# Writing out all twenty turns of a software pipeline instead of looping over nine of them

### What is the reference?

```python
def attn(x, Wc_down, Wq_up, Wkv_up, Wc_proj):
    latent = x @ Wc_down                       # 128 -> 64
    q = (latent @ Wq_up).reshape(B, T, 16, 8)
    kv = latent @ Wkv_up
    k, v = kv[..., :8], kv[..., 8:]
    att = jnp.einsum('bthd,bsd->bhts', q, k) / np.sqrt(8)
    att = jax.nn.softmax(jnp.where(causal, att, -jnp.inf), axis=-1)
    return jnp.einsum('bhts,bsd->bthd', att, v).reshape(B, T, C) @ Wc_proj

def ffn(x, ternary_weight, bias, act_scale):
    scale = jnp.maximum(act_scale, 1e-05)
    x_dq = jnp.clip(jnp.round(x / scale), -127, 127) * scale
    return jnp.einsum('bsi,oi->bso', x_dq, ternary_weight - 1.0) + bias

x = x + attn(layernorm(x), ...)
x = x + ffn(layernorm(x), ...)
```

### Which lines change?

Every engine's stream is now made by one plain loop in the program generator over all turns, so that turns 3 to 11 are written out too. The turn number is then a constant everywhere: the loop instruction, the computed wait values and the increments of `apart` are gone from these turns. The work, its order on each engine and the buffers are the same.

```diff
         def run_turns(eng, turn):
-            for it in range(FIRST_TURN, STEADY[0]):
-                turn(it, it % RING)
-            with eng.Fori(0, (STEADY[1] - STEADY[0]) // RING) as i:
-                for u in range(RING):
-                    turn(i * RING + (STEADY[0] + u), (STEADY[0] + u) % RING)
-            for it in range(STEADY[1], LAST_TURN):
+            for it in range(FIRST_TURN, LAST_TURN):
                 turn(it, it % RING)
```

### What does the profiler show before the change?

How to read it: one execution, slowest core, us unless ns; L and a number is a source line. 1 busy time by engine, 2 the same in 40 slices (tenths; PEclk the granted TensorE clock), 3 DMA queues, 4 the chain that set the end, 5 groups by cost and what they waited for, 6 DMA issues and landing times.

```text
span 697.3 us, 16263 instructions
## 1 busy us (share of the span) xinstructions
PE 602.0 (86%) x4808; PEld 326.0 (47%) x4808; DVE 494.3 (71%) x1245; ACT 444.7 (64%) x894; POOL 468.5 (67%) x657
## 2 busy tenths in 40 slices
PE   1458999898997999998898989899999999998851
PEld 1224455555454555555454545455555555454330
DVE  3157867787786778787687878787979887888122
ACT  2202767776757677776568677777768686767641
POOL 7421766768687576768576776767687876757642
PEclk9995999999999999999999999999999999999985
DMA  7323040404122141404112131404131212200100
GB/s 158 86 60 103 7 124 3 128 18 111 36 67 78 20 115 22 122 20 116 34 50 80 32 114 23 124 17 116 30 101 45 71 55 48 73 17 17 33 16 15
DMA packets 83914, 43.72 MB, mean 63 GB/s; under 512 B 30672, under 2 KB 83728, under 8 KB 83728
## 3 DMA queue, kind: packets, MB, share of 16 engines
q1 hardware_dynamic: 82752, 42.34, 23.3%
q10 hardware_dynamic: 1072, 0.27, 0.2%
HBM read 8.66 MB, written 4.19 MB: 18 GB/s over the span
## 4 chain that ended last, share of the span: by engine, by line
PE 41%; POOL 16%; ACT 15%; issue 11%; SPq 9%; DVE 4%; DMA 3%; ACTq 0%; POOLq 0%; DVEq 0%
PE pv_ps L402 13%; PE max_ps L427 10%; ACT probs L538 9%; POOL probs L815 7%; PE score_ps L380 6%; SPq L290 4%; DMA q_rows<-m_parts 3%; POOL ln L784 2%; ACT z L564 2%; SPq L318 2%; PE score_ps L383 2%; PE aux_ps L473 2%; PE aux_ps L462 2%; PE aux_ps L411 1%; PE score_ps L387 1%
## 5 line engine op out<-in xcount | busy, mean ns | idle before, releaser
L625 DVE TENSOR_REDUCE neg_max<-max_ps 128x1 f32<-128x352 f32 (+15 forms) x768 | 376.2, 525 | 139.8 <-PE max_ps L427 138.5
L538 ACT ACTIVATE probs<-score_ps 128x512 f32<-128x512 f32 x640 | 344.3, 605 | 88.6 <-PE score_ps L380 68.6
L815 POOL TENSOR_SCALAR_AFFINE_SELECT probs<-probs 128x512 f32<-128x512 f32 x256 | 280.1, 1107 | 152.3 <-ACT probs L538 152.0
L427 PE MATMUL max_ps<-k_max,q_rows 104*128 104x32 bf16 (+15 forms) x1024 | 244.9, 306 | 18.6 <-DVE neg_max L625 10.2
L427 PEld LDWEIGHTS max_ps<-k_max,q_rows 104*128 104x128 bf16 x1024 | 122.7, 149 | 139.8 <-DVE neg_max L625 81.8
L402 PE MATMUL pv_ps<-probs,v_ones 128*32 128x512 f32 (+3 forms) x2048 | 182.3, 452 | 6.4 <-POOL probs L815 2.9
L380 PE MATMUL score_ps<-q_rows,k_rows 107*128 107x512 bf16 x256 | 90.5, 396 | 22.3 <-ACT probs L538 17.7
L402 PEld LDWEIGHTS pv_ps<-probs,v_ones 128*32 128x32 f32 x2048 | 47.9, 110 | 73.7 <-issue 57.6
L383 PE MATMUL score_ps<-q_rows,k_rows 107*128 107x384 bf16 x256 | 77.8, 331 | 0.3 <-ACT probs L538 0.3
L564 ACT ACTIVATE z<-x,ln 128x128 f32<-128x128 f32 x64 | 26.4, 483 | 61.4 <-POOL ln L823 61.4
L384 PE MATMUL score_ps<-q_rows,k_rows 107*128 107x128 bf16 x256 | 56.1, 219 | 0.0
(11 more groups left out here) (86 smaller groups left out, 541.3 us busy)
## 6 DMA issues: line engine op xcount, KB each, us to landing
q_rows<-q SPq DMA_DIRECT2D x144, 128.0 KB
xa<-in_L_attn_x_dram SPq DMA_DIRECT2D x16, 256.0 KB, 4.6
xr<-in_L_attn_x_dram SPq DMA_DIRECT2D x64, 64.0 KB, 2.5
out_dram<-o_sb SPq DMA_DIRECT2D x64, 64.0 KB, 2.1
k_max<-kf SPq DMA_DIRECT2D x16, 144.0 KB
k_max<-kf SPq DMA_DIRECT2D x16, 108.0 KB
q_rows<-one_hot SPq DMA_DIRECT2D x3, 512.0 KB, 6.7
q_rows<-m_parts SPq DMA_DIRECT2D x96, 8.0 KB, 2.5
```

The lines of the kernel that those rows point to most:

```text
L427: s = pe.matmul(max_ps[:, k % 3, n * width:n * width + width], half[:, i:8 * T:NTILE], k_max[ring][0:K_MAX, n64, PAIR * second:PAIR * seco ...
L538: act.activation(probs[kind][:, 512 * n:512 * n + 512], score_ps[:, (ring + chunk) % 3], ACT.Exp, scale=SCALE).then_inc(exp_done, 1)
L625: dve.tensor_reduce(neg_max[:, p, tiles[0]:tiles[0] + n], src, AX_X, ALU.max, negate=True).then_inc(max_done, 1)
L815: pool.affine_select(out=v, in_=v, compare_op=ALU.is_ge, fill=0.0, base=0, pattern=[[0, 4], [1, TQ], [TQ, 8]], channel_multiplier=-1).then ...
```

### How long did it take before?

| | before |
|---|---|
| time, median of 3 runs (lowest to highest) | 699.42 us (697.46 to 699.68) |
| time of the profiled execution | 699.03 us |
| its span | 697.3 us |
| TensorE matmul busy | 602.0 us, 86% |
| VectorE busy | 494.3 us, 71% |
| GpSimd busy | 468.5 us, 67% |
| ScalarE busy | 444.7 us, 64% |
| mean granted TensorE clock | 0.957 |
| instruction fetches, two queues | 45 packets with 0.74 MB and 45 with 0.37 MB |
| chain that ended last, largest shares | TensorE 41%, GpSimd 16%, ScalarE 15%, issue 11% |

### Did it help?

Faster: a run takes 1.4% less time than it did.

With all turns written out the kernel takes 687.1 us (median of 6 runs, 684.83 to 689.33); the kernel before took 696.79 us beside it (6 runs, 694.72 to 699.68). The ratio is 0.9861, with a 95% interval of 0.9832 to 0.9891: 9.7 us less, between 7.6 and 11.7 us.

A forecast was written before the change was run, and what follows sets the result against it. The prediction took TensorE to bound the kernel in the changed turns. From 699.4 us it took 8.7 us for the two jumps and 1.0 us for the other looped turns, giving 689.7; it predicted 689.8 us, range 686.5 to 694.5.

The forecast's parts named there:

- The size of the jumps, 8.7 us: Turns 5 to 6 and 8 to 9: the two intervals with jumps, 84.0 us, less 2 x 37.65 us, give 8.7 us.
- What a jump consists of, idle time and then a lower clock: TensorE at the jump: 2.87 us standing still, then about 1.7 us lost to a 0.57 clock, together 4.6 us.
- Why it lies on the path: TensorE at the jump waits only for its own instructions; as bounding engine, its 4.6 us lies on the path.
- Computed waits and the slower looped turns, counted at 1 us: Six looped turns without jumps, 3.1 us above written-out pace: constant waits, fewer semaphore steps, maybe clock dips; 1 us counted.
- More code to fetch, no price expected: Six more written-out turns, fetched once: no price; slower case, each stalling like a jump, about 717 us (slower: chance 0.04).

### Why was the prediction right, and where its mechanism fell short?

The main cause of the gain is that the jumps of the engines back to the loop's head, two on each, are gone. A turn with a jump in it took 41.9 and 42.1 us and takes 37.7 us now: 8.6 of the 9.7 us measured. With the loop run twice in place of three times, so with one jump, the jump's turn took 42.1 us and the turn where the second had been 37.6 us. A taken jump as such is not the cause: with two tiny loops on TensorE added to the written-out kernel, one jump of a few instructions at each of the two places, the turns took 37.7 us and the kernel 688.33 us beside 697.49 us.

**The size of the jumps, 8.7 us: right.** It was read from the marker of the turns, as the two long intervals less two at the pace of the turns already written out. In a steady pipeline the intervals of one marker give the worth of such a disturbance before anything is built.

**What a jump consists of, idle time and then a lower clock: right, as two parts that do not always come together.** The written-out kernel has 0.19 us of idle time in place of 2.87 us at that point and a granted clock of 1.00 behind it in place of 0.57. With all engines but TensorE looping, the first jump's turn took 41.8 us, with a pause of TensorE of 2.58 us and the clock at 0.60 behind it, and the second's 39.9 us, with 2.22 us and the clock at 1.00. The pauses differ by 0.36 us of these 1.9 us, so a fall of the clock costs about 1.5 us; the forecast had about 1.7 us. In the kernel before, 2.87 + 1.5 us is close to the 4.2 us that the first jump cost.

**Why it lies on the path, "TensorE stands still with nothing to wait for but its own instructions": true of TensorE, but this step missed the other engines.** The forecast laid the cost on TensorE's own jump. With TensorE alone looping the two turns took 41.8 and 42.9 us and the kernel 696.53 us beside 697.49 us, so that jump is enough. It is not the only one that is. With TensorE alone written out and the others looping, the kernel still took 693.46 us beside 697.49 us, only 0.5% less; the two turns took 41.8 and 39.9 us, and TensorE waited 2.58 us for ScalarE's copy, itself 2.24 us late at ScalarE's own jump. With ScalarE alone looping the time was 692.11 us, and with VectorE, GpSimd and the DMA-issuing engine looping 694.59 us, both beside 696.87 us for the kernel before. Each of these stalls is enough to hold the pipeline, and since all engines jump at about the same moment, they overlap. Above the 75.4 us of the written-out kernel the two turns took 9.3 us more with TensorE's jumps, 5.8 us with ScalarE's and 5.7 us with those of the three others, 20.8 us in sum, and 8.6 us with all of them at once. The total of the forecast was right because the change took all jumps away; that it had to take them from every engine was not seen. Had it written out TensorE only, the same reasoning would have promised 8.7 us, and the run of that kernel gained under half of it (a ratio of 0.9952).

**Computed waits and the slower looped turns, counted at 1 us: the size came out near by luck, and the reason given is not the one that the profile shows.** The forecast had six looped turns 3.1 us above the pace of the two written-out ones behind the loop, thought that dips of the clock may be the cause, and counted 1 us as gain. Those six turns took 229.0 us before and 226.9 us after. Most of what lies above 37.7 us a turn is in two turns of 39.0 and 38.8 us (turn 4 to 5 and 9 to 10), in which the clock was 1.00 throughout; a turn with a dip in it (6 to 7) took 37.8 us. In the slow turns TensorE waits for the landing of the small rows of maxima, 1.1 and 0.9 us. These are lines of who waited for whom in turn 4 to 5 of the kernel before (us in total, times, longest), the stretch from turn 6 to 7 of the kernel before, and who waited for whom in turn 11 to 12 of the kernel after:

```profile
PE score_ps L380 <- DMA q_rows<-m_parts: 1.1, 1, 1.1
...
254.50:292.30 37.80, 37.02 (x303) 20.21 (x301) 30.33 (x78) 27.47 (x57) 28.46 (x41) 0.95 0.26 68
...
PE score_ps L375 <- DMA q_rows<-m_parts: 1.5, 1, 1.5
```

Such turns also stand in fully written-out code: 39.3 us from turn 11 to 12 in the kernel after, and, with two tiny loops on TensorE added to it, 38.9 us from turn 4 to 5 and 41.1 us from turn 11 to 12. The kernel after had its slow turn just behind the looped stretch, so from turn 3 to turn 13 the gain beyond the jumps was 0.4 us. The other looped turns took 37.8 us against 37.7 us. Where VectorE and GpSimd loop and TensorE doesn't, they mostly took 37.8 to 38.0 us, so the computed waits cost at most about 0.3 us a turn.

**More code to fetch, no price expected: right on the price, not on the amount.** The two intervals that had the jumps took 37.7 us, so nothing stalled on the longer code. And there was not more to fetch: the written-out kernel fetched less, 38 and 30 packets against 45 and 45.

**The stretches outside turns 3 to 11 were in no term.** In the two profiled executions they differ by 2.7 us ahead of turn 3, in favour of the written-out kernel, and by 1.7 us behind turn 11, against it, which is the slow turn from 11 to 12 just named; behind turn 13 both took 173.2 us. The marker of turn 3 stood between 132.7 and 135.8 us in all the kernels profiled, whatever looped, so I take this for scatter; it wasn't pinned down further. The predicted 689.8 us started from a median of 699.42 us, and the kernel before took 696.79 us over six runs: that, not the gain, is why it lies 2.7 us above the 687.1 us measured. The gain itself was forecast at 8.7 + 1.0 = 9.7 us and measured at 9.7 us, of which the jumps account for 8.6 us; that the rest agrees so closely is luck, as it is smaller than the uncertainty of the measured gain (7.6 to 11.7 us).

### What carries over to other kernels?

Where several engines run one software pipeline as a loop, the engines' pauses at a far jump back overlap instead of adding up, and their cost is gained back in full only when every engine that feeds the path is written out: writing out the busiest engine alone gave 0.5% here in place of 1.4%. Count the jumps and measure one of them as a turn with a jump less a turn without; here that is 4.2 to 4.5 us. Fewer jumps gain about in proportion: one jump in place of two, by writing out three more turns, gave a ratio of 0.9927, where none gave 0.9861.

### What did the runs show of the hardware?

A loop saved no fetching of instructions. TensorE's queue fetched 38 packets with 0.62 MB for 9616 matmuls and weight loads when written out, which is about 64 bytes for each one run; with one jump it was 42 packets, with two 45. On the other queue it was 30 packets with nothing looping, 38 with ScalarE, 37 with the three others and 45 with all four. So each pass of a looped body was brought in anew, and each jump made some fetches on top. At a jump to the head of the body TensorE stood still for 2.87 us in the kernel before and for 2.66 us when it looped alone, and ScalarE for 2.24 us with all but TensorE looping and 1.98 us when it looped alone, whereas on TensorE a jump back over a few instructions left no trace (0.18 us of idle time against 0.19 us without it). The Trainium skill says in "Runtime: NRT & Kernel Launch", section "Instruction fetch mechanics", that prefetch is purely sequential and that a taken branch to a target outside the pages on hand forces a fetch before execution goes on. These runs agree with it, by the packets (38, 42 and 45 on TensorE's queue) and by the free near jump.

TensorE's clock was not down behind every jump. In the five kernels with two jumps each (all engines, TensorE alone, all but TensorE, ScalarE alone, and the three others looping) it fell behind seven of the ten (0.57 to 0.73 over the stretches read), each time after TensorE had idled for part of the few us before, and it stayed at 1.00 behind three with much the same idle time. In the three of these kernels where it fell behind one jump only, the turn with that jump took 1.4 to 1.9 us longer than the turn with the other. What decides it was not found.
